# Weighted products of an octet: one block of eight heads and sixteen zero products, or two blocks of four heads and four zero products each

## The diff under test

`weigh` now takes the half `a` of the octet. Each half is 16 products of four heads and then four zero products, which read only the first 256 columns of each of the four heads; together an octet has 32 products as before, and 8 zero products where it had 16. The second half of octet o-1 stands where the whole block stood, after score 2 of octet o. The first half of octet o stands in octet o itself, behind `add_max(o + 1)`. The counts of the semaphore `pv_done` follow: it now counts halves.

```diff
             def exp_head(o, i):
                 act.wait_ge(S["e_ps"], 8 * o + i + 1)
-                if i == 0:
-                    need(act, "pv_done", o - 1)
+                if i % 4 == 0:
+                    need(act, "pv_done", 2 * o - 3 + i // 4 if o > 1 else 0)
...
-                need(pool, "pv_done", 2 * b - 2)
+                need(pool, "pv_done", 4 * b - 4)
...
-                dve.wait_ge(S["pv_done"], 2 * b + 2)
+                dve.wait_ge(S["pv_done"], 4 * b + 4)
...
-            def weigh(o):
+            def weigh(o, a):
                 b, first = o // 2, o % 2 == 0
-                if first:
+                if first and a == 0:
                     pe.wait_ge(S["vz_done"], 2 * b + 2)
                     pe.wait_ge(S["vz_zero"], 7)
                     need(pe, "ov_done", b)
-                pe.wait_ge(S["p_done"], 8 * o + 8)
+                pe.wait_ge(S["p_done"], 8 * o + 4 * a + 4)
                 c = slice((o % 2) * L, (o % 2 + 1) * L)
-                for a in range(2):
-                    for k in range(2):
-                        for g in range(4):
-                            last = mm(PS[32 * g:32 * g + 32, 6, c], VZ[b % 2][:, k, g, 2 * (o % 2) + a, :], PR[o % 2][4 * a + g][:, k * L:(k + 1) * L],
-                                      start=(first and a == 0 and k == 0), stop=False, skip_group_check=True)
                 for k in range(2):
                     for g in range(4):
-                        last = mm(PS[32 * g:32 * g + 32, 6, c], nought[:, :], PR[o % 2][4 + g][:, k * L:(k + 1) * L],
-                                  start=False, stop=(not first and k == 1), skip_group_check=True)
+                        last = mm(PS[32 * g:32 * g + 32, 6, c], VZ[b % 2][:, k, g, 2 * (o % 2) + a, :], PR[o % 2][4 * a + g][:, k * L:(k + 1) * L],
+                                  start=(first and a == 0 and k == 0), stop=False, skip_group_check=True)
+                for g in range(4):
+                    last = mm(PS[32 * g:32 * g + 32, 6, c], nought[:, :], PR[o % 2][4 * a + g][:, 0:L],
+                              start=False, stop=(not first and a == 1), skip_group_check=True)
                 last.then_inc(S["pv_done"], 1)
...
                 score(o, 2)
                 if o > 0:
-                    weigh(o - 1)
+                    weigh(o - 1, 1)
                 score(o, 3)
                 ahead(1)
                 score(o, 4)
...
                 if o + 1 < NO:
                     add_max(o + 1)
+                weigh(o, 0)
                 ahead(2)
...
             octet(NO - 1, lambda: logits(0))
-            weigh(NO - 1)
+            weigh(NO - 1, 1)
```

## The program it belongs to

```python
q = einsum('oc,bct->bot', Wq, target) + bq   # 16 heads x 8 channels
k, v = ...                                    # the same from ctx
dot = einsum('bhdt,bhds->bhts', q, k) / sqrt(8)
amap = softmax(dot, axis=-1) * mask
out = einsum('bhts,bhds->bhdt', amap, v)      # the weighted products
x = x + tanh(g_xattn[1]) * out
```

## Baseline

| | us |
|---|---|
| median of three runs | 450.16 (449.87 to 450.92) |
| profiled execution, its own time | 449.04 |
| its span in the trace | 447.1 |
| TensorE (PE) busy in the span | 391.8 (88%) |
| VectorE (DVE) busy | 289.0 (65%) |
| ScalarE (ACT) busy | 169.3 (38%) |

### Profiler output for the unedited kernel

How to read it: one execution, slowest core, us unless ns; L and a number is a source line. 1 busy time by engine, 2 the same in 40 slices (tenths; PEclk the granted TensorE clock), 3 DMA queues, 4 the chain that set the end, 5 groups by cost and what they waited for, 6 DMA issues and landing times.

```text
span 447.1 us, 7111 instructions
## 1 busy us (share of the span) xinstructions
PE 391.8 (88%) x2671; PEld 270.0 (60%) x2676; DVE 289.0 (65%) x440; ACT 169.3 (38%) x302; POOL 132.9 (30%) x155
## 2 busy tenths in 40 slices
PE   6797999868578989898989797778999999999995
PEld 4442345433136555565555354666888888888884
DVE  4779988998868667576775726267454544444445
ACT  3300003652224566566574323214442442352421
POOL 2746597641230001022223511332330140131000
PEclk9889999969985899899998979889999999999999
DMA  8912122540341001111111120120130121030002
GB/s 275 313 38 56 29 62 93 186 167 0 143 148 75 1 26 37 28 41 40 49 30 50 38 95 1 50 96 0 43 95 31 29 95 41 0 123 0 0 1 94
DMA packets 22459, 30.39 MB, mean 68 GB/s; under 512 B 5016, under 2 KB 15520, under 8 KB 22304
## 3 DMA queue, kind: packets, MB, share of 16 engines
q1 hardware_dynamic: 21424, 29.48, 20.2%
q10 hardware_dynamic: 1008, 0.54, 0.4%
HBM read 20.31 MB, written 3.41 MB: 53 GB/s over the span
## 4 chain that ended last, share of the span: by engine, by line
PE 62%; DVE 23%; issue 5%; DMA 4%; ACT 3%; POOL 2%; SPq 1%; DVEq 0%; POOLq 0%
PE PS L1210 8%; PE PS L1300 6%; PE PS L1301 6%; PE PS L1302 6%; DVE negm L873 5%; PE PS L1157 3%; PE PS L1107 3%; PE PS L1214 3%; PE PS L1318 3%; PE PS L1317 3%; PE PS L1316 3%; PE PS L1194 3%; DVE bst L667 2%; PE PS L1056 2%; DVE KVP L738 2%
## 5 line engine op out<-in xcount | busy, mean ns | idle before, releaser
L873 DVE TENSOR_REDUCE negm<-PS 128x4 f32<-128x1024 f32 x64 | 75.2, 1215 | 35.6 <-PE PS L1157 35.4
L632 POOL TENSOR_TENSOR KS<-C,QS 128x768 fp32r<-128x768 f32 x17 | 31.3, 1845 | 114.2 <-ACT QS L466 114.2
L479 ACT ACTIVATE QS<-osb 128x512 fp32r<-128x512 f32 x34 | 21.5, 632 | 91.3 <-DVE osb L966 91.3
L1300 PE MATMUL PS<-HI,QS 128*128 128x512 f32 x136 | 54.5, 401 | 0.0
L1301 PE MATMUL PS<-LO,QS 128*128 128x512 f32 x136 | 54.4, 400 | 0.0
L1302 PE MATMUL PS<-HI,KS 128*128 128x512 f32 x136 | 54.1, 398 | 0.0
L963 DVE TENSOR_TENSOR KVP<-KVP,PS 128x512 f32<-128x512 f32 x34 | 23.3, 685 | 45.4 <-PE PS L1302 45.4
L429 ACT ACTIVATE KVP<-PS 128x512 f32<-128x512 f32 x64 | 34.3, 607 | 33.5 <-PE PS L1194 33.5
L1194 PE MATMUL PS<-Q,KS 32*128 32x256 f32 x256 | 42.7, 344 | 0.3
L1316 PE MATMUL PS<-QS 128*128 128x256 f32 x136 | 38.8, 285 | 3.1 <-DVE KS L973 3.1
L1318 PE MATMUL PS<-QS,KS 128*128 128x256 f32 x136 | 38.7, 284 | 0.0
(11 more groups left out here) (200 smaller groups left out, 741.9 us busy)
## 6 DMA issues: line engine op xcount, KB each, us to landing
C<-wpack_in SPq DMA_DIRECT2D x17, 448.0 KB, 3.2
KS<-KVP SPq DMA_DIRECT2D x12, 256.0 KB, 3.1
T<-kpad_in SPq DMA_DIRECT2D x16, 128.0 KB, 2.9
QS<-HI SPq DMA_DIRECT2D x8, 256.0 KB, 2.5
od_dram<-T SPq DMA_DIRECT2D x16, 128.0 KB
X<-x_in SPq DMA_DIRECT2D x2, 512.0 KB, 5.7
VA<-ctxT_in SPq DMA_DIRECT2D x1, 1024.0 KB, 9.0
CT<-ctxT_in SPq DMA_DIRECT2D x1, 1024.0 KB, 4.8
```

The lines of the kernel that those rows point to most:

```text
L873: dve.tensor_reduce(negm[:, o % 2, p // 2, g:g + 2, :], banks(g, 2).rearrange("p (g h s) -> p g h s", g=2, h=2), AX.X, ALU.max, negate=Tru ...
L1300: mm(o, WHI[r][:, c], xh[:, k, :, :], start=(k == 0), stop=False)
```

## Expected

TensorE's order was taken to set the attention's pace. Zero products less 6.9 us, wait 4.2 us back, leaving 2.7 us; with 3.2 us from the clock, 5.9 us, somewhat discounted: 445.0 us, range 441.5 to 448.8.

## Timing with the edit

Slower: a run takes 0.67% more time than it did.

The changed kernel takes 453.47 us (median of 10 runs, 450.93 to 462.25), the kernel before 450.21 us in the same series (448.86 to 451.24): ratio 1.0067, 95% interval 1.0038 to 1.0096. A second series gave 454.87 us (4 runs), ratio 1.0117 (1.0062 to 1.0172). So the change makes the kernel slower, by about 3 us.

A forecast was written before the change was run, and what follows sets the result against it.

The forecast's parts named there:

- what comes off is eight of sixteen zero products, 6.9 us: TensorE's blocks of weighted products: half of 0.86 us of zero products goes, 0.43 us an octet, about 6.9 us for sixteen.
- its way to a slower time: Fewer zero products allow three more clock falls of 1.6 us, the copy's wait eats 2.7 us: 455 us; chance of slower 0.10.
- The wait for the copy: Even octets: TensorE's first half waits for bank 6 to be copied out, 0.6 us in seven octets, 4.2 us given back.
- Splitting alone takes nothing off this path: TensorE's order in the attention: both halves of the block still stand on it, so the split itself saves nothing.
- The clock: Run of octets: with two blocks an octet, two clock falls of 1.6 us each were expected to go, 3.2 us.

## Afterwards

### Why the prediction was wrong

The forecast was 445.0 us, 5.9 us less by the sum; the kernel became 3 us slower. **The main cause is a wait that the new place of the first half makes.** In even octets this half must not start before VectorE has copied out the accumulating bank, and the copy stands behind VectorE's second maximum. With nothing but that copy moved ahead of that maximum (called the early copy below), the kernel took 447.0 us in place of 454.9 in the same series, and its even octets fell from 7.97 to 7.20 us.

- **The step that failed: "what comes off is eight of sixteen zero products, 6.9 us".** Nothing came off. The sixteen were matmul records in the trace and the eight were calls in the diff; on 32-bit floats each call leaves two records. Both kernels have 256 such records, 16 an octet. This term was 6.9 us and measures 0. Without it the prediction's own sum (450.2 us, 4.2 more for the wait, 3.2 less for the clock) gives 451.2 us, slower than before. The Trainium skill states on the page FP8 and Floating Point Precision, section TensorE Precision Notes, that a true 32-bit product takes four passes through the array; the traces show two matmul records a call and do not show passes.
- **Even made, the reduction would not have paid in the old order.** Halving the zero products of the kernel before left it at 450.5 us, and removing them all at 449.8 us: the granted clock between 150 and 240 us went from 0.96 to 0.88 and to 0.79. The prediction named this in its way to a slower time, but its sum holds nothing for it.
- **The wait for the copy** was seen, at 0.6 us (0.45 to 0.75) in seven even octets, 4.2 us. An even octet with the wait measured 0.78 us longer than an odd one; the trace has six such waits, 4.7 us. The size was close. What stood against it in the sum, the 6.9 us, was not there. Of the wait, 0.25 us lie between the end of the copy (204.90) and the start of the half (205.15).
- **"Splitting alone takes nothing off this path"** was right, but it adds something: 0.14 us an octet, 2 us in all. Products that follow matmuls of another shape take 1.00 us where those that directly follow matmuls of their own shape take 0.86, and an octet now has two such starts. With both halves one behind the other in the old place, the kernel took 449.6 us, as before. The Trainium skill says on the page TensorEngine Tiling (Array Packing), section Key Properties, that changing the tiling mode drains TensorE; the 0.14 us fit that, but no run here takes the drain by itself.
- **The clock.** The expectation that the two falls inside the run of octets would go (3.2 us) failed for the kernel as changed: one profiled execution still had one fall within those octets, another four, and each began in an even octet at the half for which TensorE had waited for the copy. Its idea held once the wait was gone: with the early copy the granted clock between 150 and 240 us is 1.00 and no block is long. With the early copy and half of the zeros removed, which the change did not do, the kernel takes 444.7 and 442.5 us in two series; that this is near the forecast does not bear out the forecast.

The account from VectorE's first to its last maximum closes for the profiled execution of 452.1 us: 4.7 us of waits, 2.0 us for the second blocks, less 1.6 us for one fall fewer, 5.1 us against 5.0 measured (116.8 against 111.8). What follows the last maximum gives 1.9 us back; which part of it does so was not tested. The slower executions of the changed kernel, up to 457.3 us, go with a lower mean granted clock (0.929 against 0.950), so there the clock costs more; why it falls at some waits and not at others stays open.

What the split is good for showed only with its wait or the zeros gone. Without any zero products the kernel before took 449.8 us, the split one with the copy where the change left it 441.1 us, and with the early copy 439.2 us. In the traces of the two split ones the clock does not fall between 150 and 240 us (granted 1.00, against 0.79 in the unsplit one), so there the zero products are only cost. This does not hold for the whole program: with the early copy and no zeros three of six executions had a mean granted clock of 0.914 to 0.933 and took 440.9 to 445.1 us, against 434.0 to 437.4 us at 0.940 to 0.948, and behind the run of octets (240 to 275 us) the traced one had 0.80.

### What to carry to other kernels

Count work in one unit: set calls against calls or records against records, because one call on 32-bit floats left two records here, and check a claimed saving against the instruction counts of both kernels. When a piece of work is moved earlier on an in-order engine, look up every semaphore that it waits for, and move what signals it as well; here one line on another engine turned 3 us of loss into 3 us of gain. The zero products gained nothing by their removal in the old order and about 8 us in the split one with the early copy (447.0 to 439.2 us), so try such filler again after each change of order.

### What the runs showed of the hardware

- The granted clock went with how the products were spaced and not with the amount of matmul work alone. One block of 1.86 us an octet (at 2.4 GHz) without zero products gave 0.79 from 150 to 240 us; the same products in two blocks gave 1.00 in both traces taken, with the late and with the early copy of the bank. The early one has that with fewer busy TensorE microseconds in that stretch (74.1 against 82.5, partly because matmuls take longer at 1.2 GHz).
- What exactly makes it fall stays open. With the copy where the change left it and zeros behind the second half only, the clock fell in four even octets at waits for the copy; without any zeros, with the same wait, it fell in none of that stretch. Neither the length of the wait nor the number of zero products explains both.
- Sixteen product records took 1.00 us after matmuls of another shape and 0.86 us directly behind a block of their own shape: such a start costs 0.14 us.
